# Query products ahead of the transposes of the mixed rows, output product behind the logits

### Which function is being tuned?

```python
q, k1, k2, v1, v2 = (heads(x + x @ W.T + b) for W, b in ...)   # 16 heads of 16
S1 = einsum('bhnd,bhne->bhde', k1, v1) / n
S2 = einsum('bhnd,bhne->bhde', k2, v2) / n
S12 = S1 * S2
y1 = q @ S1 * v2.mean(n)
y2 = S12.sum(axis=2, keepdims=True)
y3 = q @ S2 * v1.mean(n)
y4 = q @ S12
out = y1 * g1 + y2 * g2 + y3 * g3 + y4 * g4
out = layernorm(out) * ln_g + ln_b
x = x + out @ Wo.T + bo          # on layernorm(x); then the router: logits, top 4 of 8
```

### What does the change do?

TensorE does `queries` (tile n-1) directly behind `squares` and in front of `turned` (the transposes of the mixed rows of tile n-3); `output` (tile n-3) comes behind `logit` and `position`. ScalarE copies query product 0 in front of its `turned`, and products 1 and 2 right behind it, both ahead of `projected(0)`; before, they stood behind `projected(0)` and at the end of the tick. The hand-overs of `ps_qw` turn round with it: `output` now waits until the queries of the same tick have been copied (`qc`), and the queries' copies wait for the output of the tick before (`x2`). VectorE's code is the same.

```diff
@@ ScalarE: queries
                     if 0 in ks:
                         need(act, "q_done", t)
                         need(act, "o", t, back=2)
-                        need(act, "x2", t, back=2)
+                        need(act, "x2", t, back=3)
@@ ScalarE: the order of a tick
-            ticks(act, [(4, routed), (1, transposed), (3, norm_mixed), (3, mixed), (3, turned), (1, projected(0)), (0, norm),
-                        (4, split_pieces(act, experts_weights.gate_up_high)), (0, last_norm), (1, queries((0,))),
-                        (3, norm_out), (1, projected(1)), (1, queries((1, 2)))], last_norm_end)
+            ticks(act, [(4, routed), (1, transposed), (3, norm_mixed), (3, mixed), (1, queries((0,))), (3, turned), (1, queries((1, 2))), (1, projected(0)),
+                        (0, norm), (4, split_pieces(act, experts_weights.gate_up_high)), (0, last_norm),
+                        (3, norm_out), (1, projected(1))], last_norm_end)
@@ TensorE: output
                 need(pe, "ot_l", t)
                 need(pe, "x2", t, back=1)
-                need(pe, "qc", t, back=-1, per=6)
+                need(pe, "qc", t, back=-2, per=6)
@@ TensorE: queries
             def queries(t, p):
+                need(pe, "xa_l", t)
                 need(pe, "qc", t, back=1, per=6)
@@ TensorE: the order of a tick
-            ticks(pe, [(4, routed), (1, transposed), (2, squares), (3, turned), (1, projected(0)),
-                       (3, output), (1, queries), (4, logit), (5, position), (1, projected(1)),
+            ticks(pe, [(4, routed), (1, transposed), (2, squares), (1, queries), (3, turned), (1, projected(0)),
+                       (4, logit), (5, position), (3, output), (1, projected(1)),
                        (0, last_norm), (2, mix)], last_norm_end)
```

### What does the profiler show before the change?

How to read it: one execution, slowest core, us unless ns; L and a number is a source line. 1 busy time by engine, 2 the same in 40 slices (tenths; PEclk the granted TensorE clock), 3 DMA queues, 4 the chain that set the end, 5 groups by cost and what they waited for, 6 DMA issues and landing times. The chain is left out here.

```text
span 1315.5 us, 25139 instructions
## 1 busy us (share of the span) xinstructions
PE 1234.7 (94%) x8037; PEld 1103.3 (84%) x8037; DVE 941.0 (72%) x1614; ACT 849.8 (65%) x1460; POOL 413.2 (31%) x439
## 2 busy tenths in 40 slices
PE   7989999999999999999789999669999999999994
PEld 6979999999999999997677777547888888888884
DVE  2467777877777777776567777637878777887872
ACT  2367887787887777886445555225767666766762
POOL 2000000000000000000114554542666676666675
PEclk9999999999999999999899999869999999999997
DMA  4598999999999988655100111135655556554540
GB/s 164 179 257 241 248 250 244 244 251 245 242 251 248 244 248 239 182 161 153 49 1 34 49 44 44 57 100 178 157 140 139 142 140 154 149 147 118 136 92 0
DMA packets 105728, 209.21 MB, mean 159 GB/s; under 512 B 20681, under 2 KB 47057, under 8 KB 105682
## 3 DMA queue, kind: packets, MB, share of 16 engines
q1 hardware_dynamic: 79650, 166.78, 42.3%
q0 software_dynamic: 26032, 41.87, 15.9%
HBM read 164.98 MB, written 47.38 MB: 161 GB/s over the span
## 5 line engine op out<-in xcount | busy, mean ns | idle before, releaser
L1439 POOL DMA_DIRECT2D r_xs<-a_bias_row x47 | 28.7, 610 | 472.7 <-PE ps_s L600 472.7
L495 DVE TENSOR_TENSOR n_lo<-n_raw,n_hi 112x1024 fp32r<-112x1024 f32 x128 | 156.3, 1221 | 15.3 <-ACT n_hi L370 15.1
L1723 POOL DMA_INDIRECT out<-e_y,e_token x92 | 155.3, 1688 | 35.1 <-issue 29.8
L633 PE MATMUL ps_m<-v_hi,w_hi 128*128 128x256 f32 x512 | 150.0, 293 | 4.5 <-DVE w_lo L500 4.5
L1792 ACT ACTIVATE stage<-e_ps_u,e_gub 128x512 f32<-128x512 f32 x92 | 63.3, 688 | 137.2 <-PE e_ps_u L1956 121.4
L500 DVE TENSOR_TENSOR w_lo<-ps_v,w_hi 128x512 fp32r<-128x512 f32 x128 | 87.7, 685 | 88.7 <-ACT w_hi L382 88.7
L633 PE MATMUL ps_m<-v_lo,w_hi 128*128 128x256 f32 x512 | 144.7, 283 | 0.0
L633 PE MATMUL ps_m<-v_hi,w_lo 128*128 128x256 f32 x512 | 144.7, 283 | 0.0
L600 PE MATMUL ps_s<-halves,g_hi 128*128 128x404 f32 x512 | 141.5, 357 | 0.2 <-DVE halves L490 0.2
L370 ACT ACTIVATE n_hi<-n_raw 112x1024 fp32r<-112x1024 f32 x128 | 135.0, 1055 | 1.5 <-DMA n_raw<-ctxN 1.5
L490 DVE TENSOR_TENSOR halves<-stage,halves 128x1616 fp32r<-128x1616 f32 x64 | 117.8, 1841 | 17.3 <-ACT halves L363 17.3
(11 more groups left out here) (264 smaller groups left out, 3443.0 us busy)
## 6 DMA issues: line engine op xcount, KB each, us to landing
stage<-ctxT SPq DMA_DIRECT2D x64, 808.0 KB, 7.0
n_raw<-ctxN SPq DMA_DIRECT2D x64, 448.0 KB, 5.9
n_raw<-ctxN SPq DMA_DIRECT2D x64, 384.0 KB, 7.4
r_xs<-a_bias_row POOLq DMA_DIRECT2D x47, 514.0 KB, 4.7
e_gu_raw<-gu SPq DMA_DIRECT2D x46, 512.0 KB, 4.1
e_x_raw<-r_xs SPq DMA_DIRECT2D x23, 514.0 KB, 4.5
e_dn_raw<-dn SPq DMA_DIRECT2D x23, 512.0 KB, 3.3
rows<-ws_w SPq DMA_DIRECT2D x4, 1024.0 KB, 7.0
```

The source lines that it names most:

```text
L495: dve.tensor_tensor(n_lo[b][:, :, :], n_raw[c % 2][:, :, b, :], n_hi[b][:, :, :].bitcast(F32), ALU.subtract).then_inc(n_lo_done, 1)
L633: mm = pe.matmul(ps_m[:, 0:D], x[:, h, k, :, :], y[:, ft, :], start=c == 0 and h == 0 and k == 0 and i == 0, stop=c == CH - 1 and h == 1 a ...
L1723: pool.indirect_dma_start(flat, bass.IndirectOffsetOnAxis(ap=token[u % 4][:, j:j + 1], axis=0), y[u % 2][:, j, :], None, bounds_check=ROWS ...
```

### How fast was the old version?

| | before |
|---|---|
| time, median of 3 runs | 1316.4 us (1315.79 to 1322.07) |
| profiled execution, its own time | 1317.2 us |
| its span | 1315.5 us |
| TensorE busy over the span | 1234.7 us (94%) |
| VectorE, ScalarE busy over the span | 941.0 us (72%), 849.8 us (65%) |
| stretch 740 to 800 us (latent attention, full pipeline): TensorE, VectorE, ScalarE, GpSimd busy | 55.67, 45.28, 30.40, 31.00 us |
| granted TensorE clock in that stretch | 1.00 |
| TensorE's waits for `a_on` in front of the transposes of the mixed rows, 650 to 850 us | 11.5 us, 15 times |

### What was expected?

TensorE was taken to set the latent attention's tick of about 11.6 us; 0.35 us more in some 14 full ticks (5 us) and about 1 us in the drain gave 1322 us, 8 in 10 between 1313 and 1329.

### What happened to the run time?

New time over old: 1.0137, so slower.

| | before | after |
|---|---|---|
| time, median | 1316.99 us (4 runs, 1315.79 to 1322.07) | 1336.84 us (4 runs, 1330.34 to 1340.26) |
| ratio, 95% interval | | 1.0137 [1.0089, 1.0186] |
| second series, beside each other: median | 1318.74 us (13 runs) | 1337.13 us (4 runs) |
| ratio, 95% interval | | 1.0143 [1.0112, 1.0174] |
| span of the profiled execution | 1315.5 us | 1328.6 us |

The change makes the kernel slower by 1.4%. The profiled execution after was the fastest of its four; its span is 13.1 us longer, while the medians differ by some 18 to 20 us. The rest is taken up further down.

A forecast was written before the change was run, and what follows sets the result against it.

The forecast's parts named there:

- by which path: ScalarE's query copies ahead of kv_hi: kv_lo starts at about 4.5 us, not 3.6, so the router's index comes 0.9 us later.
- its sum: Latent attention: about 0.35 us a tick, 5 us over some 14 full ticks, plus about 1 us in the drain.
- the tick: Latent attention, about 11.6 us, set by TensorE: to grow by about 0.35 us, 5 us over some 14 full ticks.
- The slack: Between the router's index on VectorE and the transposes of xf on TensorE: 0.73 us, perhaps 0.5 after the semaphore.
- the drain: End of the latent attention: output product behind the logits on the path to the end, about 1 us more in all.
- the gap is filled and comes back elsewhere: TensorE's 0.80 us idle before the transposes of the mixed rows: filled by the queries, expected to come back elsewhere.

The follow-up runs named there:

- the kernel with both edits: The changed kernel with the copies of the third query product left out and ticks 0 to 2 in the old order: 1323.49 us, ratio 1.0030.

### Why was the prediction right in kind and wrong in size?

**Predicted and measured.** The prediction gave 1322 us, with 8 chances in 10 for 1313 to 1329 us; the kernel took 1336.8 us. It was right that the change would cost time, and by which path; its sum was too small.

**What the change cost.** In every tick the first k/v product came later, since TensorE now does the queries ahead of it, and ScalarE copied the queries in front of the copy of that product's high half, which starts VectorE's long run to the router's index. The run started 0.99 us later in the tick: 0.58 us by TensorE's order and 0.41 us by the copies. The slack took 0.54 us of it, and the tick of the latent attention grew by 0.47 us (11.54 to 12.01 us). With two of the six copies left out, and TensorE's order unchanged, the tick was 11.60 us. In the first ticks, moreover, the queries no longer cover the hand-over of the k/v bank: the first tile's normalized rows came 4.5 us later, about 3 us of it by the order. With these two copies left out and the first three ticks in the old order the time came down from 1337.1 to 1323.5 us, where the kernel before took 1318.7 us.

**Where the sum failed.** It was 0.35 us in each of 14 full ticks and 1 us for the drain. It put the first ticks at nothing without giving a reason, and they cost 4.5 us up to the first normalized rows; the fifteen intervals between the tiles' rows cost 8.35 us and not 5; and it gave TensorE's clock no part, while most executions after had a lower mean clock than the one first profiled and took some 6 us longer than it.

**Right: the gap is filled and comes back elsewhere.** The prediction said that the 0.80 us of TensorE's idle time in front of the transposes of the mixed rows would be filled and would come back in front of the transposes of xf, the normalized rows for the router. The trace after shows the first at no wait and the second at 0.65 to 0.73 us in the full ticks, ended by VectorE's logits or index. The low half of the first k/v product was to start about 4.5 us behind the end of the squares, and started 4.51 us behind it in the tick shown (754.29, squares ending at 749.78); the index was to come 0.9 us later in the tick, and ended 9.13 us into it and not 8.24.

**Right: which part does it.** With the output product alone put behind the logits, the old kernel took 1319.2 us (ratio 0.9997): no cost. Leaving out the two copies in the old kernel changed nothing either (ratio 1.0008), so it is their place that costs. The copies cost because the queries' new place on TensorE has used up the slack already: with them left out TensorE still waits 0.66 us in front of the transposes of xf.

**The price of the copies.** Six copies in a row took 2.20 us in the first tile's tick, single ones 0.45 to 0.49 us. The Trainium skill's page "ScalarE: Activation LUTs" (section "What ACT_TABLE_LOAD costs") gives 280 ns + 0.833 ns a column with a per-partition bias, 93 ns more for a per-partition scale, and an overlap of 93 ns between neighbours; an estimate from that page is 0.48 us for one and 2.4 us for six. The measurement, a little below, decides.

**Mis-sized: the tick.** The sum had 0.35 us a tick, 5 us over 14 ticks (its own terms, 0.9 us later and 0.5 us of slack, leave 0.4). The full tick grew by 0.47 us. The terms were nearly right: over eight full ticks the run started 0.99 us later, 3.54 to 4.53 us behind the squares, where the prediction read 3.6 us before from one tick; the slack was 0.54 us; and 0.03 us came behind the transposes of xf. The intervals next to the full ticks grew more, the first two by 1.2 us each, and so the fifteen came to 8.35 us.

**Missed: the start of the stage.** The sum took the full ticks and a drain and gave the first ticks no term. In the old order the query products stand between the two k/v products on TensorE and fill the time in which ScalarE and VectorE empty the one bank that both use. In the full pipeline other products do that; in the first two ticks there are none, and TensorE waited 1.50 and 1.91 us for the low half. The first normalized rows (a_on) came 4.5 us later (26.73 us and not 22.20 behind the start of the copy that ends the cross attention), and the next two intervals were 1.2 us longer each. With only the first three ticks in the old order these waits fell to 0.4 us together. Not all of the 4.5 us is the order: the granted clock between 650 and 660 us was 0.66 and not 0.83. Between an execution of the changed kernel at 0.51 and one at 0.52 with the first three ticks in the old order (and two copies left out) the difference was about 3 us (27.69 against 24.57 us).

**Wrong: the drain.** The prediction added 1 us for the output product behind the logits at the end. In the first trace after the last interval was 0.08 us longer and the time behind it 0.3 us shorter.

**Missed: the clock.** The prediction gave the clock no part. The 13.1 us between the two profiled spans are 0.5 us ahead of the stage, 4.5 us of start and 8.35 us of intervals, with 0.3 us given back at the end. The medians differ by 18 to 20 us. Seven of the eight executions after had a mean granted clock of 0.961 to 0.970, where the first one profiled had 0.975, and took 1335.4 to 1340.7 us, not 1330.3. The one of these that was traced, 6.1 us longer in its span, had a granted clock of 0.66 and not 1.00 between 700 and 710 us (interval 3 of 14.82 and not 12.19 us) and a slower last tick and start of the experts. That TensorE's clock has two levels, 1.2 and 2.4 GHz, and that activity lifts it to the upper one, is what the Trainium skill's page "TensorE: Matmul & The Clock Gate" says (section "Part 1: The HAM clock gate"); the traces agree in the levels: the changed kernel's second trace shows 0.50 from 650 to 655 us and 1.00 from 660 to 665 us.

**What stays open.** Why the clock falls in one execution and not in the other: in both traces of the changed kernel TensorE was busy about 6.9 of the 10 us ahead of 700 us, and only one fell. Nor is the last 4.8 us between the kernel with both edits and the old one taken apart. Its one trace is of an execution slower than its median, and its first normalized rows after 24.57 us are no later than the old order shows in other executions (22.20 us in the trace before, 24.67 us with the output product alone moved).

### What carries over to other kernels?

Filling an idle gap of the busiest engine gains only if neither the moved work nor what follows it on the other engines pushes back what that engine waits for next. Follow the moved result to its consumer's queue, and see what now stands behind it there: each engine of this kernel takes its steps in the order of its list, so a copy placed early delays everything behind it, even when its engine is busy for half of the time (the copy of the high half started 0.50 us after its product was complete). Count the slack once for all that moves: here TensorE's order used it up, and the copies then cost their full 0.41 us a tick. And look at the first ticks of a pipeline by themselves: work that merely fills in the steady state can be the only cover at the start.

### What did the runs show of the hardware?

Half-clock stretches of TensorE in the first ticks of a stage vary between executions of the same kernel and are worth some us: in two executions of the changed kernel the granted clock between 700 and 710 us was 1.00 and 0.66, and the interval between two tiles there was 12.19 and 14.82 us. Over whole executions a lower mean clock goes with a longer time: the changed kernel took 1330.3 us at a mean granted clock of 0.975 and 1340.3 us at 0.961, and the kernel with both edits 1317.9 us at 0.974 and 1329.8 us at 0.967.

An edit that takes idle time out of the first ticks can seem useless by itself and pay together with another: putting the first three ticks back in the old order took 1335.1 us against 1336.8, and with the two copies left out as well 1323.5 against 1329.5 us with the copies alone left out. By itself it ran at mean clocks of 0.965 to 0.971, together with the other in eight of ten executions at 0.971 to 0.974. That the clock is the reason is likely, but not shown: the one trace of each has the same half-clock stretches.
